# Half of a gated expert sum scaled on ScalarE and added by identity products on TensorE

**Profile.** How to read it: one execution, slowest core, us unless ns; L and a number is a source line. 1 busy time by engine, 2 the same in 40 slices (tenths; PEclk the granted TensorE clock), 3 DMA queues, 4 the chain that set the end, 5 groups by cost and what they waited for, 6 DMA issues and landing times.

```text
span 162.2 us, 3040 instructions; the slowest of 8 cores (161.2 to 162.2 us)
## 1 busy us (share of the span) xinstructions
PE 153.3 (95%) x1100; PEld 119.5 (74%) x1100; DVE 106.1 (65%) x276; ACT 65.1 (40%) x167; POOL 53.0 (33%) x74
## 2 busy tenths in 40 slices
PE   6989999999999999999999999999999999999970
PEld 6948976667876566788658778776888888888960
DVE  0098569659879898579999569886726322431374
ACT  3003723616126286755400576631443342324331
POOL 7303640000004000076710103871475401576710
PEclk9999999999999999999999999999999999999997
DMA  2999999970000000000000000045000005400002
GB/s 47 230 320 316 339 342 343 333 289 8 4 0 0 0 4 0 0 4 2 0 0 4 0 0 0 4 131 133 0 0 2 0 8 163 98 0 0 4 0 65
DMA packets 3775, 12.95 MB, mean 80 GB/s; under 512 B 400, under 2 KB 2000, under 8 KB 3120
## 3 DMA queue, kind: packets, MB, share of 16 engines
q1 hardware_dynamic: 3760, 12.75, 25.5%
HBM read 12.45 MB, written 0.29 MB: 79 GB/s over the span
## 4 chain that ended last, share of the span: by engine, by line
PE 80%; DVE 13%; ACT 3%; issue 2%; DVEq 0%
PE bank L556 13%; PE bank L576 9%; PE bank L366 8%; PE bank L472 7%; PE bank L392 5%; PE bank L584 4%; PE bank L420 4%; PE bank L379 4%; DVE ln_r L832 2%; PE bank L277 2%; PE bank L449 2%; DVE experts L863 2%; PE bank L290 2%; PE bank L533 1%; PE bank L493 1%
## 5 line engine op out<-in xcount | busy, mean ns | idle before, releaser
L1170 POOL TENSOR_TENSOR experts<-experts,pt 128x256 f32<-128x256 f32 x32 | 21.0, 669 | 22.0 <-ACT experts L1091 13.2
L1183 POOL TENSOR_TENSOR experts<-experts,pt 128x512 f32<-128x512 f32 x14 | 17.6, 1267 | 30.6 <-DVE experts L863 30.5
L556 PE MATMUL bank<-xT,trees 128*128 128x256 f32 x96 | 26.4, 381 | 0.0
L902 DVE TENSOR_SCALAR experts<-bank,pack_scan 128x256 f32<-128x256 f32 x24 | 11.4, 482 | 17.5 <-PE bank L556 7.0
L1091 ACT ACTIVATE experts<-bank,pack_scan 128x256 f32<-128x256 f32 x24 | 11.4, 476 | 27.0 <-PE bank L556 12.9
L863 DVE TENSOR_TENSOR_SCAN experts<-experts,bank 128x512 f32<-128x512 f32 x16 | 18.9, 1206 | 1.3 <-PE bank L493 0.8
L556 PEld LDWEIGHTS bank<-xT,trees 128*128 128x128 f32 x96 | 16.5, 190 | 3.0 <-issue 0.4
L576 PE MATMUL bank<-experts,trees 128*128 128x256 f32 x64 | 17.0, 380 | 0.0
L366 PE MATMUL bank<-kblk,qrow 128*128 128x512 f32 x32 | 16.5, 603 | 0.0
L472 PE MATMUL bank<-pt,adecs 128*128 128x256 f32 x64 | 16.3, 384 | 0.2 <-DVE pt L846 0.2
L769 DVE TENSOR_REDUCE mx<-bank 128x4 f32<-128x512 f32 x16 | 11.0, 686 | 5.4 <-PE bank L366 5.3
(11 more groups left out here) (182 smaller groups left out, 274.4 us busy)
## 6 DMA issues: line engine op xcount, KB each, us to landing
experts<-in_experts SPq DMA_DIRECT2D x2, 2048.0 KB, 16.4
...
```

The costliest lines, as they stand in the source:

```text
L556: m = MM(P[h][k % 2][:, 0:T], fw1[:, f, c, :], xT[h][:], start=True, stop=f > 0)
L902: V.tensor_scalar(hid[h][k % 4], P[h][k % 2][:, 0:T], fb1[:, k:k + 1], 0.0, ALU.add, ALU.max)._wait_ge(hid_ps[h], k + 1).then_inc(hid_dve[ ...
L1170: Q.tensor_tensor(x, x, picked[h][:, (k - CH) * T:(k - CH + 1) * T], ALU.mult)._wait_ge((hid_act, hid_dve)[k % 2][h], k // 2 + 1).then_inc ...
L1183: Q.tensor_tensor(by_seq(hs[h][u % STATES], T), by_seq(hs[h][u % STATES], T), bc[h][:, T:2 * T].unsqueeze(1).to_broadcast([128, 2, T]), AL ...
```

**Timings so far.**

| | before |
|---|---|
| time, median of 3 runs | 164.0 us (163.98 to 164.15) |
| the profiled execution's own time | 163.72 us |
| its span, slowest core | 162.2 us |
| TensorE products, busy | 153.3 us (95%) |
| TensorE weight loads, busy | 119.5 us (74%) |
| VectorE, busy | 106.1 us (65%) |
| ScalarE, busy | 65.1 us (40%) |
| GpSimd, busy | 53.0 us (33%) |
| the chain that ended last | PE 80%, DVE 13%, ACT 3%, issue 2% |

**Computes.**

```python
x = _layernorm(x + attn(x))                       # 0
x = _layernorm(x + cross_attn(x, ctx))            # 1
x = _layernorm(x + experts(x))                    # 2
x = _layernorm(x + state_space(x))                # 3
x = _layernorm(x + cross_attn2(x, ctx))           # 4
x = _layernorm(x + tree_attention(x))             # 5

def experts(x):                                   # _L0_ffn_ref, cut
    logits = (xt @ w_gate.T).astype(jnp.float32)
    top_logits, top_idx = jax.lax.top_k(logits, TOP_K)
    top_gates = jax.nn.softmax(top_logits, axis=-1).astype(x.dtype)
    gates = (jax.nn.one_hot(top_idx, E, dtype=x.dtype) * top_gates[..., None]).sum(axis=1)
    y = jnp.zeros_like(xt)
    for e in range(E):
        h = xt @ w_in[e].T
        y = y + gates[:, e:e + 1] * (h @ w_out[e].T)
```

**Modification.**

- In each half the last four of eight experts leave VectorE. ScalarE reads their PSUM blocks, scales each by its token's gate and writes it to `scaled` (`moe_scale`, eight blocks a half); TensorE adds the four blocks of each 128 tokens in PSUM by products with the identity (`moe_sum`, eight products a half); VectorE adds that sum once to its own (`moe_add`).
- `fill` is called 10 times where it was 32 times. At the front, up to the first attention's mixing, seven calls (five of them before the first half's projection) become four (one there). In the second half's expert stage 21 before `turn(0, 4)` and two before `att_out(0, 0)` become one and four. The one behind `turn(0, 3)` stays, the last one before `att_out(1, 1)` goes. `WARM` is 7 where it was 8.
- The calls of all four engines stand in a new order. Around the second half's experts, `normalize(0, 3)` now comes before `moe_add(1)` and the statistics of the second half; `turn(0, 4)` comes ahead of `turn(1, 3)` with `att_scores(0, 0)` between them; near the end both `att_turn` calls come ahead of the last leaves.

```diff
-WARM = 8
+WARM = 7
+MOE_ACT = (4, 4)
...
+        scaled = [[cols(hs[h][i // 4], i % 4) for i in range(G * MOE_ACT[h])] for h in range(HALVES)]
...
+        def moe_at(h):
+            return 2 if MOE_ACT[h] > 4 else 0
+
+        gates_at = [0] * HALVES
...
+            def moe_sum(h, b):
+                n = MOE_ACT[h]
+                for i in range(n):
+                    m = MM(cols(P[h][moe_at(h)], b), ident, scaled[h][b * n + i], start=(i == 0), stop=(i == n - 1))
+                    if i % 4 == 0:
+                        m._wait_ge(moe_ready, 2 + G * sum(MOE_ACT[:h]) + b * n + i + 4)
+                m.then_inc(moe_out_ps[h], 1)
...
-            warm_up(); turn(0, 0); fill(0, 1, 0); fill(0, 1, 0); fill(0, 1, 0); fill(0, 1, 0); fill(0, 1, 0); attn0_qkv(0)
-            turn(1, 0); fill(0, 0, 0); attn0_qkv(1); attn0_kv(0); fill(0, 1, 0); attn0_mix(0); ctx_hk(0); ctx_hv(0)
...
-            moe_logits(1); moe_experts(1, 0); moe_experts(1, 1); fill(0, 0, 0); fill(0, 0, 0); fill(0, 0, 0)
-            ssm_gather(0, 1); moe_experts(1, 2); moe_experts(1, 3); ssm_turn(0); fill(0, 1, 0); fill(0, 1, 0)
-            fill(0, 1, 0); fill(0, 1, 0); fill(0, 1, 0); fill(0, 1, 0); fill(0, 1, 0); fill(0, 1, 0); fill(0, 1, 0)
-            fill(0, 1, 0); fill(0, 1, 0); fill(0, 1, 0); fill(0, 1, 0); fill(0, 1, 0); fill(0, 1, 0); fill(0, 1, 0)
-            fill(0, 1, 0); turn(0, 4); turn(1, 3); att_scores(0, 0); ssm_in(1); att_turn(0, 0); fill(0, 0, 0)
...
+            warm_up(); turn(0, 0); fill(0, 1, 0); attn0_qkv(0); turn(1, 0); fill(0, 0, 0); attn0_qkv(1); fill(0, 0, 0); fill(0, 0, 0)
+            attn0_kv(0); attn0_mix(0); ctx_hk(0); ctx_hv(0); attn0_out(0); attn0_kv(1); ctx_ak(0); ctx_av(0)
...
+            moe_logits(0); moe_experts(0, 0); scores_turn(1, 3); moe_experts(0, 1); moe_experts(0, 2)
+            moe_experts(0, 3); scores(1, 6); moe_sum(0, 0); moe_sum(0, 1); values(1, 0); scores_turn(1, 4)
+            scores(1, 7); scores_turn(1, 5); turn(0, 3); fill(0, 1, 0); scores_turn(1, 6); ssm_in(0)
...
+            ssm_gather(0, 0); turn(1, 2); ssm_rates(0, 7); moe_logits(1); moe_experts(1, 0); moe_experts(1, 1)
+            moe_experts(1, 2); ssm_gather(0, 1); moe_experts(1, 3); ssm_turn(0); moe_sum(1, 0); moe_sum(1, 1)
+            fill(0, 1, 0); turn(0, 4); fill(0, 0, 0); fill(0, 0, 0); att_scores(0, 0); turn(1, 3); fill(0, 0, 0)
+            fill(0, 0, 0); att_turn(0, 0); ssm_in(1); att_out(0, 0); ssm_rates(1, 0); ssm_inp(1); ssm_rates(1, 1)
+            ssm_rates(1, 2); turn(0, 5)
...
+            att_scores(1, 1); tree_hidden(1, 22); tree_hidden(1, 23); att_turn(0, 1); tree_leaves(0, 22)
+            tree_leaves(0, 23); tree_leaves(1, 19); att_turn(1, 1); tree_leaves(1, 20); tree_leaves(1, 21)
+            tree_leaves(1, 22); tree_leaves(1, 23); att_out(0, 1); att_out(1, 1)
...
-                    if b == 0 and w == 2:
+                    if b == 0 and w == 2 and MOE_ACT[h] == 0:
...
+                gates_at[h] = steps[h]
+
+            def moe_add(h):
+                own(h)
+                if MOE_ACT[h] < E:
+                    dve.wait_ge(moe_acc[h], G * (E - MOE_ACT[h]))
+                step(h, V.tensor_tensor(ln_r[h][:], P[h][moe_at(h)][:, 0:T], (ln_r if MOE_ACT[h] < E else x2)[h][:], ALU.add)._wait_ge(moe_out_ps[h], 1 + 2 * G + G))
...
+            score_max(1, 5); moe_top(0); moe_index(0); moe_one_hot(0); score_shift(1, 5); moe_gate_sum(0)
+            moe_both(0); moe_gate_inv(0); moe_gates(0); moe_combine(0, 0); moe_combine(0, 1); moe_combine(0, 2)
+            moe_combine(0, 3); score_max(1, 6); moe_add(0); ln_stats(0, 2); ln_aggr(0); normalize(0, 2)
+            score_shift(1, 6); score_max(1, 7)
...
+            moe_gate_inv(1); moe_gates(1); moe_combine(1, 0); ssm_y(0); moe_combine(1, 1); ssm_sum(0)
+            ln_stats(0, 3); ln_aggr(0); moe_combine(1, 2); moe_combine(1, 3); normalize(0, 3); moe_add(1)
+            ln_stats(1, 2); ln_aggr(1); normalize(1, 2); att_max(0, 0); ssm_relu(1); ssm_dt(1); ssm_dtu(1)
+            att_inv(0, 0);
...
+            def moe_scale(h, b):
+                n = MOE_ACT[h]
+                if b == 0:
+                    act.wait_ge(dve_step[h], gates_at[h])
+                for i in range(n):
+                    part4, k = divmod(E - n + i, 4)
+                    e = A(scaled[h][b * n + i], cols(P[h][((2, 3), (0, 1))[part4][b]], k), ACT.Copy, scale=gates[h][:, b, E - n + i:E - n + i + 1])
+                    if k == 0:
+                        e._wait_ge(moe_out_ps[h], part4 * G + b + 2)
+                    e.then_inc(moe_ready, 1)
...
+            ln_exp(1); ssm_decay(0, 6); turned(1, 2); ssm_decay(0, 7); gate(1); moe_scale(1, 0); moe_scale(1, 1)
```

More of the change, by code:

```diff
@@ L595, in _ @@
[L595 to L604, removed]
@@ new lines, in _ @@
+            attn0_kv(0); attn0_mix(0); ctx_hk(0); ctx_hv(0); attn0_out(0); attn0_kv(1); ctx_ak(0); ctx_av(0)
+            attn0_mix(1); ctx_hk(1); ctx_mk(0); ctx_hv(1); turn(0, 1); ctx_ak(1); attn0_out(1); heads_q(0)
+            ctx_av(1); fold_expert(0, 0); scores(0, 0); scores(0, 1); fold_expert(0, 1); scores_turn(0, 0)
+            scores(0, 2); scores(0, 3); scores_turn(0, 1); fold_expert(0, 2); scores(0, 4); scores_turn(0, 2)
+            fold_expert(0, 3); scores_turn(0, 3); turn(1, 1); ctx_mk(1); scores(0, 5); heads_q(1); values(0, 0)
@@ new lines, in _ @@
+            scores(0, 6); scores_turn(0, 4); scores(0, 7); scores_turn(0, 5); scores(1, 0); scores_turn(0, 6)
+            scores(1, 1); scores_turn(0, 7); scores(1, 2); values(0, 1); fold_expert(1, 0); fold_expert(1, 1)
+            scores_turn(1, 0); mlp_in(0); fold_expert(1, 2); scores_turn(1, 1); scores(1, 3); mlp_out(0)
+            scores(1, 4); fold_scan(); fold_expert(1, 3); scores(1, 5); turn(0, 2); fold_step(); scores_turn(1, 2)
+            moe_logits(0); moe_experts(0, 0); scores_turn(1, 3); moe_experts(0, 1); moe_experts(0, 2)
@@ new lines, in _ @@
+            moe_experts(0, 3); scores(1, 6); moe_sum(0, 0); moe_sum(0, 1); values(1, 0); scores_turn(1, 4)
+            scores(1, 7); scores_turn(1, 5); turn(0, 3); fill(0, 1, 0); scores_turn(1, 6); ssm_in(0)
+            scores_turn(1, 7); ssm_rates(0, 0); ssm_inp(0); values(1, 1); ssm_rates(0, 1); ssm_rates(0, 2)
+            ssm_rates(0, 3); mlp_in(1); ssm_rates(0, 4); mlp_out(1); ssm_rates(0, 5); ssm_rates(0, 6)
+            ssm_gather(0, 0); turn(1, 2); ssm_rates(0, 7); moe_logits(1); moe_experts(1, 0); moe_experts(1, 1)
@@ new lines, in _ @@
+            moe_experts(1, 2); ssm_gather(0, 1); moe_experts(1, 3); ssm_turn(0); moe_sum(1, 0); moe_sum(1, 1)
+            fill(0, 1, 0); turn(0, 4); fill(0, 0, 0); fill(0, 0, 0); att_scores(0, 0); turn(1, 3); fill(0, 0, 0)
+            fill(0, 0, 0); att_turn(0, 0); ssm_in(1); att_out(0, 0); ssm_rates(1, 0); ssm_inp(1); ssm_rates(1, 1)
+            ssm_rates(1, 2); turn(0, 5); ssm_rates(1, 3); tree_nodes(0); ssm_rates(1, 4); tree_hidden(0, 0)
+            tree_mask(0, 0); tree_sel(0); tree_hidden(0, 1); ssm_rates(1, 5); tree_hidden(0, 2); tree_leaves(0, 0)
@@ new lines, in _ @@
+            tree_mask(0, 1); ssm_rates(1, 6); ssm_gather(1, 0); tree_mask(0, 2); tree_hidden(0, 3)
+            tree_leaves(0, 1); tree_mask(0, 3); ssm_rates(1, 7); tree_hidden(0, 4); tree_mask(0, 4)
+            tree_leaves(0, 2); tree_leaves(0, 3); tree_hidden(0, 6); tree_hidden(0, 5); tree_leaves(0, 4)
+            tree_mask(0, 5); tree_mask(0, 6); ssm_gather(1, 1); tree_hidden(0, 7); tree_mask(0, 7)
+            tree_leaves(0, 5); tree_hidden(0, 8); tree_hidden(0, 9); tree_leaves(0, 6); ssm_turn(1)
@@ new lines, in _ @@
+            tree_leaves(0, 7); tree_hidden(0, 10); tree_leaves(0, 8); tree_hidden(0, 11); tree_hidden(0, 12)
+            tree_leaves(0, 9); turn(1, 4); tree_leaves(0, 10); tree_hidden(0, 13); att_scores(1, 0)
+            tree_hidden(0, 14); tree_leaves(0, 11); tree_hidden(0, 15); tree_leaves(0, 12); att_turn(1, 0)
+            tree_hidden(0, 16); tree_leaves(0, 13); tree_hidden(0, 17); att_out(1, 0); tree_hidden(0, 18)
+            tree_hidden(0, 19); tree_leaves(0, 14); tree_leaves(0, 15); tree_leaves(0, 16); tree_leaves(0, 17)
@@ new lines, in _ @@
+            tree_hidden(0, 20); tree_hidden(0, 21); turn(1, 5); tree_leaves(0, 18); tree_hidden(0, 22)
+            tree_nodes(1); tree_hidden(1, 0); tree_hidden(1, 1); tree_mask(1, 0); tree_mask(1, 1); tree_sel(1)
+            tree_leaves(0, 19); tree_hidden(1, 2); tree_mask(1, 2); tree_leaves(1, 0); tree_hidden(1, 3)
+            tree_hidden(1, 4); tree_mask(1, 3); tree_leaves(1, 1); tree_leaves(1, 2); tree_mask(1, 4)
+            att_scores(0, 1); tree_leaves(1, 3); tree_hidden(1, 5); tree_mask(1, 5); tree_leaves(1, 4)
@@ new lines, in _ @@
+            tree_hidden(1, 6); tree_mask(1, 6); tree_hidden(1, 7); tree_leaves(0, 20); tree_mask(1, 7)
+            tree_leaves(0, 21); tree_leaves(1, 5); tree_hidden(1, 8); tree_hidden(1, 9); tree_leaves(1, 6)
```

(97 more changed lines are left out.)

31 lines of the change are left out of this document (removed).

**Outcome.** The kernel now needs 1.1% more time.

The kernel after takes 165.77 us (median of 4 runs, 165.36 to 166.33) against 164.02 us (163.98 to 164.15): ratio 1.011, interval 1.0077 to 1.0143. It is slower by 1.75 us where 1.9 us of gain were forecast.

What follows compares the result with a forecast made beforehand. The prediction took TensorE, busy 95% of the span, as the bound, held up by VectorE where it only fills time. Front 0.7 us plus second half 1.2 us made 1.9 us of gain: 162.1 us, range 160.7 to 163.9.

Steps and rivals of the forecast that it cites:

- The first half: First half's gated sum: 1.7 us leaves VectorE, nearly full TensorE takes on 1.9 us of products; counted as nothing.
- The second half: Second half's gated sum: products end near 87.5 us, normalization comes earlier; 1.2 us taken of 1.7 us.
- The front: Before the first projection: four of five fillers go, up to 1.2 us free, 0.7 us taken.
- The reservation: At the front: the weights' arrival and the clock's rise may hold back some of the 1.2 us.
- The new order: From about 95 us, where TensorE is full to 156 us: the new order of calls counted as zero.
- The dropped fillers: 22 fillers of 0.23 us each, 5.1 us of TensorE removed, and one warm-up product.
- The strongest rival: First half's products lose 1.9 us plus about 0.7 us of stalls, against 1.9 us gained: 164.7 us; slower 0.14.

**Why the prediction was wrong.**

The prediction was 162.1 us, a gain of 1.9 us; the kernel takes 165.77 us instead of 164.02 us. **The main cause: in the stretch of the first half's expert sum, as it is now computed and ordered, TensorE loses 2.0 us where the prediction counted nothing, more than the front and the second half give back.** The sum's eight identity products take 1.95 us back to back in a stretch that was already full. Computing them twice added 1.78 us of TensorE, 1.94 us of time and 1.7 us on the typical core (the median of all core spans).

The table shows where the lag builds up. Each row is a point at which TensorE has done the same calls in all three kernels, fillers and identity products aside: when it is reached before, and how much later or earlier (-) in the kernel after and in the kernel after with the first half's sum put back on VectorE. Values are us, medians of the eight cores of one execution.

| point | before | after | first half's sum back on VectorE |
|---|---|---|---|
| first attention's mixing, `attn0_mix(0)` | 12.53 | -0.32 | -0.26 |
| behind the first layer norm's transpose | 18.92 | +0.42 | +0.48 |
| ahead of the first half's products | 57.43 | +0.15 | +0.22 |
| behind them, `ssm_in(0)` | 63.38 | +2.12 | +1.53 |
| ahead of the second half's expert stage, `ssm_gather(0, 0)` | 76.47 | +2.36 | +1.77 |
| behind it, `ssm_inp(1)` | 96.25 | +1.22 | +0.64 |
| last output products, `att_out(1, 1)` | 156.12 | +1.52 | +0.81 |

- **The first half was counted as zero.** This is the step that failed. The prediction saw TensorE nearly full and 1.9 us of products coming, and set the 1.7 us saved on VectorE against them. The products took 1.95 us without a gap around them, and the stretch lost 2.0 us (+0.15 to +2.12). With this sum put back on VectorE the typical core is 0.8 us faster (162.7 against 163.5 us), and the stretch still loses 1.3 us: in the new order an exponential on ScalarE then stands behind the late logarithm, and TensorE waits 1.05 us for it. So 0.7 us of the 2.0 us goes back to the way of summing, and 1.3 us to the new order of calls, which costs it with the sum on VectorE too. In the old order, with the scalings ahead of another exponential, the same sum cost 3.4 us of time.
- **The second half was to gain 1.2 us.** The stretch gained 1.1 us (+2.36 to +1.22), but the agreement is luck, as the working behind it does not hold. The scalings were timed from the gates, at 0.36 us each. Their size was too high (eight in 2.17 to 2.37 us), and with this sum alone in the old order they started 1.6 us after the gates, when TensorE had the expert products ready. Its products ended at 88.48 us, VectorE idled 1.10 us for them, and the normalization came at 90.34 us where it had been at 90.36 us. An engine's saved busy time had been counted as time, without following the last block through scaling, products and add. In the new kernel gates to normalization take 0.6 us less; how the rest divides between dropped fillers and new order stays open.
- **The front was to gain 0.7 us.** It gained 0.3 us up to the first attention's mixing. The reservation that the clock's rise might hold some back was right: on some cores, mostly those whose input lands late, the first projection ran at half the rate (four products in 2.93 us and not 1.58 us), and one slow core sets the time. With the fillers back no core did that, and the time stayed at 165.90 us: dropping these fillers is worth nothing either way.
- **The new order was counted as zero behind 95 us and not priced ahead of it.** Between the first mixing and the first layer norm's transpose it loses 0.7 us, with the first half's sum on either engine and also with the front's fillers back (+0.13 to +0.88), and 0.3 us of that is made good by 57 us. Behind 96 us it loses another 0.3 us. The order was not run by itself, and why it costs the 0.7 us stays open.
- **The dropped fillers gave little time.** The prediction counted 5.1 us of them. TensorE's busy time did not fall (152.9 us before and after, median of eight cores): some 4.2 us of products came, and its idle time grew by 1.7 us.
- **The strongest rival had the right sign.** It said 164.7 us: the first half's products at their full length, 1.9 us, and 0.7 us of stalls, against 1.9 us of gains. The 1.9 us came true. The stalls did not: no wait stands ahead of the products in the new kernel. In their place came the new order's losses, and of the gains 1.4 us came.

"VectorE → ScalarE" looks cheap on a per-block view: a scaling takes 0.27 to 0.30 us here, VectorE's multiply-add 0.27 us. The Trainium skill (Trainium Architecture — The Big Picture, The five engines, in one table) names simple arithmetic as what ScalarE is not for, with VectorE up to about three times faster per element; on these float32 blocks of 128 columns out of PSUM the traces show the two equal. The cost lay in the hand-overs, the products and the order.
